# First attention: mask added by VectorE, maximum subtracted by GpSimd, one exponential per head with ScalarE's accumulator

**Profiler page.** How to read it: one execution, slowest core, us unless ns; L and a number is a source line. 1 busy time by engine, 2 the same in 40 slices (tenths; PEclk the granted TensorE clock), 3 DMA queues, 4 the chain that set the end, 5 groups by cost and what they waited for, 6 DMA issues and landing times. The chain is left out here.

```text
span 1081.1 us, 21043 instructions
## 1 busy us (share of the span) xinstructions
PE 949.3 (88%) x6438; PEld 861.8 (80%) x6438; DVE 863.2 (80%) x1570; ACT 429.3 (40%) x901; POOL 440.7 (41%) x339
## 2 busy tenths in 40 slices
PE   6869999888999978777799999999968888888897
PEld 4759999876999967656599999999867777777786
DVE  0869888676888858989667777777769999999996
ACT  3413333242333312234255555555544444444442
POOL 1433333532333345674310000101257776667774
PEclk9989999899999989897799999999989999999998
DMA  9220000000000040001000000000000000000000
GB/s 296 80 48 1 0 0 0 1 1 1 1 0 0 0 126 23 0 0 12 1 1 0 0 0 0 0 0 0 2 1 5 15 15 17 17 15 15 15 16 29
DMA packets 30028, 20.30 MB, mean 19 GB/s; under 512 B 15036, under 2 KB 28716, under 8 KB 29996
## 3 DMA queue, kind: packets, MB, share of 16 engines
q1 hardware_dynamic: 29996, 19.89, 6.4%
HBM read 15.37 MB, written 4.19 MB: 18 GB/s over the span
## 5 line engine op out<-in xcount | busy, mean ns | idle before, releaser
L1362 POOL TENSOR_TENSOR X<-X,crow 128x256 f32 (+1 forms) x32 | 23.5, 733 | 206.0 <-DVE xn L193 206.0
L659 POOL TENSOR_TENSOR pn<-ex,rs 128x1232 f32<-128x1232 f32 x32 | 72.1, 2253 | 57.4 <-DVE rs L608 57.4
L121 PE MATMUL d_ps_g<-wgu_high,xqT_high 128*128 128x352 f32 x256 | 87.0, 340 | 8.3 <-DVE xqT_low L1678 8.3
L121 PE MATMUL d_ps_y<-wd_high,hqT_high 128*128 128x256 f32 x192 | 60.6, 316 | 35.0 <-DVE X L1694 34.4
L121 PE MATMUL a_ps_s<-M_high,xnT_high 128*128 (+2 forms) x192 | 82.4, 429 | 7.5 <-DVE sc L596 5.6
L122 PE MATMUL d_ps_g<-wgu_low,xqT_high 128*128 128x352 f32 x256 | 84.2, 329 | 0.0
L123 PE MATMUL d_ps_g<-wgu_high,xqT_low 128*128 128x352 f32 x256 | 84.2, 329 | 0.0
L664 POOL TENSOR_TENSOR X<-X,bo 128x256 f32 (+1 forms) x32 | 23.6, 739 | 148.4 <-DVE xn L193 148.4
L1298 POOL TENSOR_TENSOR q_v<-q_in,q_inv 128x960 f32<-128x960 f32 (+2 forms) x37 | 60.5, 1636 | 51.0 <-DVE q_inv L1291 51.0
L542 PE MATMUL a_ps_y<-VO_high,pT_high 128*128 (+1 forms) x320 | 80.0, 290 | 0.7 <-ACT pT_high L694 0.7
L1722 POOL TENSOR_TENSOR q_in<-sg,su 128x704 f32<-128x704 f32 x32 | 80.3, 2508 | 0.2 <-ACT su L1803 0.2
(11 more groups left out here) (223 smaller groups left out, 2957.0 us busy)
## 6 DMA issues: line engine op xcount, KB each, us to landing
X<-in_x SPq DMA_DIRECT2D x4, 1024.0 KB, 8.9
out<-X SPq DMA_DIRECT2D x32, 128.0 KB, 1.7
wnat<-in_ffn_gu SPq DMA_DIRECT2D x1, 1408.0 KB, 8.3
mask<-in_mask_a SPq DMA_DIRECT2D x4, 308.0 KB, 5.9
mask<-in_mask_c SPq DMA_DIRECT2D x4, 308.0 KB, 6.1
WkT<-in_L_WkT SPq DMA_DIRECT2D x2, 512.0 KB, 5.3
WvT<-in_L_WvT SPq DMA_DIRECT2D x2, 512.0 KB, 7.2
Wq<-in_L_Wq SPq DMA_DIRECT2D x1, 1024.0 KB, 10.2
```

What stands on the lines that cost most here:

```text
L121: nc.tensor.matmul(out, lh, rh, start=first, stop=False, **kw)
L659: nc.gpsimd.tensor_tensor(by_head(pn[:]), by_head(ex[:]), rs[:].unsqueeze(2).to_broadcast([P, H, NK]), ALU.mult).then_inc(norm_done, 1)
```

**Old kernel.**

| what | us |
|---|---|
| median of 3 runs | 1085.97 (1085.40 to 1088.79) |
| span of the profiled execution | 1081.1 |
| first attention, first half, about | 58 to 206 |
| first attention, second half, about | 242 to 386 |
| busy over the span: TensorE, VectorE, ScalarE, GpSimd | 949.3, 863.2, 429.3, 440.7 |
| one step: from a transpose of `xn` (L503) at 124.21 to the next at 133.03 | 8.82 |
| mask product on TensorE (L516), mean of one | 0.353 |
| subtraction of the maximum, 128x462 out of PSUM (L596), mean | 0.630 |
| maximum, 128x924 out of PSUM (L585), mean | 1.107 |
| exponential, 128x1232 (L701), mean | 1.234 |
| sums, 128x1232 (L602), mean | 1.430 |
| rows' transposed copy on ScalarE (L685), mean | 0.385 |

**Task.**

```python
sim = jnp.einsum('bhid,bhjd->bhij', q, k) * SCALE
neg = -jnp.finfo(sim.dtype).max
sim = jnp.where(tgt_mask == 0, neg, sim)
sim = jnp.where(src_mask[:, None, :], sim, neg)
attn = jax.nn.softmax(sim, axis=-1)
out = jnp.einsum('bhij,bhjd->bhid', attn, v)
```

**Modification.** TensorE no longer adds the mask; it signals after each of the three groups of heads. VectorE adds the mask while it copies a group's scores from PSUM to SBUF, and takes the group's maximum from there. GpSimd subtracts the maximum in SBUF, group by group, behind the normalisation of the tile before. ScalarE runs one exponential per head, whose accumulator writes the head's sum, in place of one exponential per tile, and VectorE's sums fall away. The reciprocal moves to the head of VectorE's step.

```diff
@@ TensorE, scores(t)
-                                if later(t):
-                                    pe.wait_ge(sub_done, t)
...
                                 for g, (h0, h1) in enumerate(HEADS):
+                                    if later(t):
+                                        pe.wait_ge(masked, NG * (t - 1) + g + 1)
                                     o = bank_cols(ps_s, h0, h1)
...
-                                    mm = nc.tensor.matmul(by_head(o), identb[:],
-                                                          bias_a[:, t, :].unsqueeze(1).to_broadcast([P, h1 - h0, NK]),
-                                                          start=False, stop=True)
-                                    if g >= 1:
-                                        mm.then_inc(scores_done, 1)
...
+                                    mm.then_inc(scores_done, 1)
@@ VectorE
-                            def maxima(t):
...
-                            def subtract(t):
...
+                            def masked_scores(t, g):
+
+                                h0, h1 = HEADS[g]
+                                s = by_head(sc[:, h0 * NK:h1 * NK])
+                                dve.wait_ge(scores_done, NG * t + g + 1)
                                 if later(t):
...
+                                    dve.wait_ge(exp_done, NG * (t - 1) + g + 1)
+                                nc.vector.tensor_tensor(s, by_head(bank_cols(ps_s, h0, h1)),
+                                                        bias_a[:, t, :].unsqueeze(1).to_broadcast([P, h1 - h0, NK]),
+                                                        ALU.add).then_inc(masked, 1)
+                                dve.wait_ge(masked, NG * t + g + 1)
+                                nc.vector.tensor_reduce(mx[:, h0:h1], s, AX.X, ALU.max).then_inc(max_done, 1)
...
-                            def sums(t):
-                                dve.wait_ge(exp_done, t + 1)
-                                nc.vector.tensor_reduce(sm[:], by_head(ex[:]), AX.X, ALU.add).then_inc(sum_done, 1)
 
                             def reciprocals(t):
-                                dve.wait_ge(sum_done, t + 1)
+                                dve.wait_ge(exp_done, NG * (t + 1))
...
                             def step(t):
+                                if has(t - 1):
+                                    reciprocals(t - 1)
                                 if has(t - 3):
                                     residual(t - 3)
                                 if has(t + 1):
                                     front(t + 1)
-                                if has(t - 1):
-                                    sums(t - 1)
                                 if has(t - 3):
                                     statistics(t - 3)
-                                if has(t - 1):
-                                    reciprocals(t - 1)
                                 if has(t - 2):
                                     low_p(t - 2)
                                 if has(t):
-                                    maxima(t)
+                                    for g in range(NG):
+                                        masked_scores(t, g)
                                 if has(t + 1):
                                     low_x(t + 1)
-                                if has(t):
-                                    subtract(t)
@@ GpSimd
+                            def subtract(t):
+                                for g, (h0, h1) in enumerate(HEADS):
+                                    pool.wait_ge(max_done, NG * t + g + 1)
+                                    s = by_head(sc[:, h0 * NK:h1 * NK])
+                                    nc.gpsimd.tensor_tensor(s, s, mx[:, h0:h1].unsqueeze(2).to_broadcast([P, h1 - h0, NK]),
+                                                            ALU.subtract).then_inc(sub_done, 1)
+
                             def step(t):
+                                if has(t - 1):
+                                    norm(t - 1)
+                                if has(t):
+                                    subtract(t)
                                 if has(t + 1):
                                     bias(t + 1)
-                                if has(t - 1):
-                                    norm(t - 1)
@@ ScalarE
-                            def exps(t):
-                                act.wait_ge(sub_done, t + 1)
-                                if later(t):
+                            def exps(t, g):
+
+                                act.wait_ge(sub_done, NG * t + g + 1)
+                                if g == 0 and later(t):
                                     act.wait_ge(norm_done, t)
-                                nc.scalar.activation(ex[:], sc[:], ACT.Exp).then_inc(exp_done, 1)
+                                for h in range(*HEADS[g]):
+                                    op = nc.scalar.activation(ex[:, h * NK:(h + 1) * NK], sc[:, h * NK:(h + 1) * NK], ACT.Exp,
+                                                              accum_out=sm[:, h:h + 1])
+                                op.then_inc(exp_done, 1)
 
                             def step(t):
                                 if has(t - 2):
                                     probs(t - 2)
+                                if has(t):
+                                    exps(t, 0)
                                 if has(t + 1):
                                     front(t + 1)
                                 if has(t):
-                                    exps(t)
+                                    exps(t, 1)
+                                    exps(t, 2)
```

More of the change, by code:

```diff
@@ L453, in build @@
             xn_ready, xT_done, xT_out, xT_low = (sem("a_" + n) for n in ("xn_ready", "xT_done", "xT_out", "xT_low"))
-            scores_done, max_done, sub_done, exp_done = (sem("a_" + n) for n in ("scores_done", "max_done", "sub_done", "exp_done"))
-            sum_done, recip_done, norm_done = (sem("a_" + n) for n in ("sum_done", "recip_done", "norm_done"))
+            scores_done, masked, max_done, sub_done, exp_done = (
+                sem("a_" + n) for n in ("scores_done", "masked", "max_done", "sub_done", "exp_done"))
+            recip_done, norm_done = (sem("a_" + n) for n in ("recip_done", "norm_done"))
+            NG = len(HEADS)
             pT_done, pT_out, pT_low, y_done, bias_in, x_done, stats_done = (
@@ L507, in scores @@
                                 pe.wait_ge(xT_low, t + 1)
-                                if later(t):
-                                    pe.wait_ge(sub_done, t)
                                 b = (t - t0) // TB
                                 for g, (h0, h1) in enumerate(HEADS):
+                                    if later(t):
+                                        pe.wait_ge(masked, NG * (t - 1) + g + 1)
                                     o = bank_cols(ps_s, h0, h1)
                                     for c in range(DC):
-                                        split_product(nc, o, [x[:, c, :] for x in xnT], [m[:, c, b, h0 * NK:h1 * NK] for m in M],
-                                                      c == 0, False)
-                                    mm = nc.tensor.matmul(by_head(o), identb[:],
-                                                          bias_a[:, t, :].unsqueeze(1).to_broadcast([P, h1 - h0, NK]),
-                                                          start=False, stop=True)
-                                    if g >= 1:
-                                        mm.then_inc(scores_done, 1)
+                                        mm = split_product(nc, o, [x[:, c, :] for x in xnT],
+                                                           [m[:, c, b, h0 * NK:h1 * NK] for m in M], c == 0, c == DC - 1)
+                                    mm.then_inc(scores_done, 1)
                             def prob_transposes(t):
@@ L569, in low_x @@
                                 if later(t):
-                                    dve.wait_ge(scores_done, 2 * t)
+                                    dve.wait_ge(scores_done, NG * t)
                                 nc.vector.tensor_tensor(xnT[1][:], ps_x[:, 0:D].rearrange("p (c n) -> p c n", c=DC), xnT[0][:],
@@ L591, in subtract @@
-                            def subtract(t):
-                                dve.wait_ge(max_done, t + 1)
-                                if later(t):
[L594 to L598, removed]
@@ L683, in front @@
                                 if later(t):
-                                    act.wait_ge(scores_done, 2 * t)
+                                    act.wait_ge(scores_done, NG * t)
                                 nc.scalar.activation(xnT[0][:], ps_x[:, 0:D].rearrange("p (c n) -> p c n", c=DC),
```

**After the run.** The edit cost 6.5% of the run time.

The changed kernel takes 1156.56 us (median of 4 runs, 1154.11 to 1159.29) against 1085.68 us before: a ratio of 1.0647, with a 95% interval of 1.0621 to 1.0673. That is 71 us slower. The profiled execution spans 1154.5 us.

A forecast was written before the change was run, and what follows sets the result against it. The bound was a loop through VectorE, GpSimd and ScalarE: 2.7 + 1.2 + 0.85 + 4.8 + 0.4 + 0.7 = 10.6 us, 1.8 us above 8.82; over some 30 steps 54 us more, 1140 us (1090 to 1195).

The forecast's parts named there:

- TensorE sets the pace: First attention: TensorE, busy 105.24 of 106 us, sets the 8.82 us step; losing three of 21 products saves 0.57 us a step.
- The ring is longer than TensorE's step: First attention: the new order closes a loop through VectorE, GpSimd and ScalarE, 10.6 us, 1.8 us above 8.82; slower, chance 0.83.
- VectorE from the residual to the low parts of the split probabilities: VectorE after the reciprocal: residual, normalisation, statistics and low parts of the probabilities, without the sums, take about 2.7 us.
- First mask addition and maximum: VectorE on the first group of heads: mask 0.63 us and half of 1.11 us for the maximum, 1.2 us.
- first subtraction: GpSimd on the first group of heads: subtracting the maximum takes 462/1232 of the normalisation's 2.25 us, 0.85 us.
- Sixteen exponentials: ScalarE, one exponential per head: 16 at an estimated 0.3 us each, 4.8 us; each 0.1 us moves the total by 48 us.
- the copy between them: ScalarE's copy of the next rows, standing between the exponentials: 0.39 us, entered in the loop as 0.4 us.
- The ring in sum: Whole loop through three engines: 2.7 + 1.2 + 0.85 + 4.8 + 0.4 + 0.7 = 10.6 us a step.
- Some 30 steps: Count of steps that each grow by 1.8 us, adding 54 us to the kernel.
- The way to the other side: ScalarE's exponentials every 0.16 us: loop 8.4 us or less, TensorE the limit at about 8.25 us, 1069 us; faster, chance 0.13.

**Why the prediction held, and where its terms were off.**

Predicted were 1140 us (1090 to 1195); measured 1156.56 us, 71 us slower where 54 us were forecast. The direction and the mechanism held. Two terms of the sum were mis-sized in opposite directions, one of them because a hold between two engines was not seen.

The main cause: the new order closes a ring through three engines that takes 11.53 us, against a step of 8.82 us that TensorE had set. VectorE's step begins with the reciprocal, which needs all exponentials of the tile before; ScalarE's exponentials need GpSimd's subtraction; that needs VectorE's mask addition and maximum, which stand late in the same step. Of the 2.71 us by which a step grew, the largest part is one instruction: VectorE's normalisation of the next tile's rows, 2.17 us in place of 0.41 us, since it starts 0.2 us behind GpSimd's normalisation of the probabilities and is held until that ends. With this instruction moved ahead of the reciprocal, and nothing else changed, the kernel took 1112.63 us: 44 of the 71 us. With it moved and the per-head exponentials replaced by three exponentials and VectorE's sums, 1093.53 us: 63 of the 71 us.

Step by step:

- TensorE sets the pace before and loses 0.57 us a step. The first is so (105.24 of 106 us busy), the second too: with the mask products put back into the changed kernel TensorE's wait for the rows fell from 1.04 to 0.47 us. It is worth nothing here, since the time stayed (1157.86 us).
- The ring is longer than TensorE's step. Right: the waits of the changed kernel run round it, and each cut on it shortened the step.
- VectorE from the residual to the low parts of the split probabilities, about 2.7 us. This is the step that failed. It took 4.35 us (134.31 to 138.66 us in the trace). The 2.7 us were read from a step in which the normalisation met no work of GpSimd (the stretch also held the reciprocal, some 0.15 us that the sum counted again). The change moves the reciprocal to the head of VectorE's step, so that GpSimd starts its 2.25 us just before VectorE normalises. Cutting GpSimd's instruction in four shortened VectorE's from 2.17 to 0.63 us and the kernel to 1121.26 us, with VectorE's program as it was.
- First mask addition and maximum 1.2 us, first subtraction 0.85 us. Nearly right: 138.66 to 140.04 and 140.04 to 141.03 us, 1.38 and 0.99 us with the hand-overs.
- Sixteen exponentials of 0.3 us, 4.8 us, and 0.4 us for the copy between them. Too much: they follow each other every 0.25 us, and with the copy all take 4.39 us (141.03 to 145.42 us), 0.8 us less. The range was built on this price, which missed by less than the term above.
- The ring in sum: 10.6 us forecast, 11.53 us measured: 1.65 us too little from the residual to the low parts, 0.8 us too much at the exponentials. That the forecast came this near is in part luck, since the two errors point opposite ways: with the exponentials alone put right the same sum would have given 9.8 us, some 30 us slower in place of 54.
- Some 30 steps. The 71 us are 26 times 2.71 us; in 24 steps the normalisation was held. At the ramps of each half the stages are not all there.
- The way to the other side: exponentials that follow each other every 0.16 us, so that TensorE stays the limit and the kernel gets faster. Not here: they follow every 0.25 us.

The hold, as the Trainium skill tells it on the page "SBUF — State Buffer", section "Who interferes with whom": VectorE and GpSimd share one pair of ports as an exclusive lock, the instruction that starts first has it to its end and the other blocks, and tensor_scalar, the kind of the normalisation, is among those that can want it. This case's trace agrees: 2.17 us when GpSimd's 2.25 us had begun first, 0.32 us when VectorE was first. It shows the other side too: with the normalisation moved and the sums put back, GpSimd's bias addition took 0.89 us in place of some 0.74 us where VectorE had begun 0.12 us ahead of it. Starts that lie closer do not tell who came first: where VectorE's record began some 0.02 us ahead in the same kernel, and in two steps 0.06 and 0.11 us, it was VectorE that was held.

What stays open: the 6.5 us left between 1093.53 us and the kernel before, 1086.98 us when measured with it, were not taken apart further. VectorE is then busy for 100.68 of 106 us in the first half, so that its own work comes near to being a limit. GpSimd's subtraction was not undone by itself.

**What to carry to other kernels.**

When work is spread over more engines, draw the ring that the in-order queues close and add up its durations; no engine need be full for it to set the step, and work taken off the engine that was full is then worth nothing. Take the durations from a stretch in which the neighbours do what they will do after the change: an instruction of VectorE like this normalisation, a tensor_scalar from SBUF to SBUF, may be held for the whole of a GpSimd instruction that started just before it. An instruction that no one on the ring waits for belongs into the queue's idle wait, ahead of the wait that ends last: here that gave 43.9 us. A long GpSimd instruction beside such work may be cut into parts: here that gave 35.3 us.

**What the runs showed of the hardware.**

The hold looks like work: the blocked normalisation counts as 2.17 us busy and its row shows no idle time before it, so that only the unusual mean (1237 ns against 406 ns) gives it away. It ended 0.14 to 0.16 us behind the GpSimd instruction in three kernels, whether that took 2.25, 0.74 or about 0.7 us. VectorE instructions with an input in PSUM (the low parts, 1.66 us) ran beside GpSimd's 2.25 us without being held. Nor was every instruction from SBUF to SBUF held: with the normalisation moved ahead of the reciprocal, the statistics of a tile's rows took 0.43 us beside the same 2.25 us, against 0.41 us in the changed kernel, where GpSimd's had just ended.

ScalarE's accumulator is read by an instruction of its own, 0.19 us long; with it one 77-column exponential follows another every 0.25 us, and 16 of them with their sums take 4.1 us, where one exponential of the 1232 columns took 1.234 us and VectorE's sums 1.43 us.
